# A graph network's third layer as one loop: turned projections, run maxima by two scans a group, exponents spread by a head matrix

## The diff under test

The relation layer writes its finished rows, in the order of their records, by one plain DMA a group into a new DRAM tensor `xc`, and scatters only the first tile of each group to the output. `attention_scores` and the third layer's `attention_sums` become one loop, `attention_layer`, over the 10 groups: it gathers source and target rows from `xc`; its projections have features on partitions and edges along the row ([128, 500]); the score of a head is a product with a 0/1 head matrix; the maximum of a run is found by a forward and a backward scan within the group, with a carry that is rescaled from group to group; the exponents of 8 heads are spread to 128 partitions by a product with the transposed head matrix; the finished rows go to `xc` by a plain DMA. The 60 scatters of the relation layer that were left out (six a group) are done in this loop, from rows loaded back from `xc`. The fourth layer gathers from `xc`, adds the third layer's row on VectorE, and stores without accumulation. Three index columns are added where the edge records are made. The diff, cut to its core:

```diff
+            for t in steps:
+                sp.wait_ge(rows_ready, t.g * 2 + 2)
+                sp.dma_start(rows_of(xc, t.g, G, TE), C.x_own[:, t.g * G:(t.g + 1) * G, :]).then_inc(kept, 16)
+            sp.wait_ge(kept, 16 * NG)
...
             def store(t):
                 pool.wait_ge(rows_ready, t.g * 2 + 2)
                 pool.sem_inc(passed, 1)
-                for j in range(G):
-                    i = t.g * G + j
-                    pool.indirect_dma_start(out[:, :], IOA(C.put[:, i:i + 1], 0), C.x_own[:, i, :], None,
-                                            bounds_check=N - 1, oob_is_err=False).then_inc(put, 16)
+                i = t.g * G
+                pool.indirect_dma_start(out[:, :], IOA(C.put[:, i:i + 1], 0), C.x_own[:, i, :], None,
+                                        bounds_check=N - 1, oob_is_err=False).then_inc(put, 16)
...
-def attention_scores(nc, K, A, V, out):
+def attention_layer(nc, K, A, V, C, xc, out):
...
+            def load_spare(t):
...
+                for k in range(2):
+                    at = (2 * t + k) * GE + TE
+                    sp.dma_start(spare[:, k, :, :], xc[at:at + GE - TE, :].rearrange("(j p) d -> p j d", p=TE)) \
+                        .then_inc(spare_in, 16)
+            def store(t):
+                sp.wait_ge(x3_ready, 2 * t + 2)
+                sp.dma_start(rows_of(xc[2 * E:3 * E, :], t, G, TE), x3[:, t % 2, :, :]).then_inc(x3_out[t % 2], 16)
+            load_spare(0)
+            for t in range(NG):
+                if t >= 2:
+                    store(t - 2)
+                if t + 1 < NG:
+                    load_spare(t + 1)
...
+            def fetch_dst(t):
+                if t >= DB:
+                    pool.wait_ge(x3_ready, 2 * (t - DB) + 2)
                 pool.sem_inc(passed, 1)
                 for j in range(G):
...
+                    pool.indirect_dma_start(x_dst[:, t % DB, j, :], None, xc[0:2 * E, :], IOA(V["at_dst"][:, i:i + 1], 0),
+                                            bounds_check=2 * E - 1, oob_is_err=False).then_inc(x_dst_in[t % DB], 16)
+            def fetch_src(t):
+                if t >= 2:
+                    pool.wait_ge(shifted, 2 * (t - 2) + 2)
+                pool.sem_inc(passed, 1)
+                for j in range(G):
+                    i = t * G + j
+                    pool.indirect_dma_start(x_src[:, t % 2, j, :], None, xc[0:2 * E, :], IOA(V["at_src"][:, i:i + 1], 0),
+                                            bounds_check=2 * E - 1, oob_is_err=False).then_inc(x_src_in[t % 2], 16)
+            def put_spare(t):
+                pool.wait_ge(spare_in, 32 * t + 32)
+                pool.sem_inc(passed, 1)
+                for k in range(2):
+                    for j in range(1, G):
+                        i = (2 * t + k) * G + j
+                        pool.indirect_dma_start(out[:, :], IOA(C.put[:, i:i + 1], 0), spare[:, k, j - 1, :], None,
+                                                bounds_check=N - 1, oob_is_err=False).then_inc(spare_put, 16)
...
+            for t in (1, 2):
+                fetch_dst(t)
+                fetch_src(t)
+            for t in range(NG):
+                put_spare(t)
+                if t + 3 < NG:
+                    fetch_src(t + 3)
+                    fetch_dst(t + 3)
...
+            def products(t):
+                for c in range(DC):
+                    dve.wait_ge(enc_ready, 2 * t + c + 1)
+                    dve.wait_ge(dst_mm, 2 * t + c + 1)
+                    dve.wait_ge(s_mm, t)
+                    dve.scalar_tensor_tensor(out=prod[:, c, :], in0=enc[:, c, :], scalar=a_dst[:, c:c + 1],
+                                             in1=p_dst[c][:, 0:GE], op0=ALU.add, op1=ALU.mult).then_inc(enc_scaled, 1)
+                for c in range(DC):
+                    dve.wait_ge(proj_kept, 2 * t + c + 1)
+                    dve.wait_ge(enc_scaled, 2 * t + c + 1)
+                    dve.scalar_tensor_tensor(out=prod[:, c, :], in0=proj[:, t % 2, c, :], scalar=a_src[:, c:c + 1],
+                                             in1=prod[:, c, :], op0=ALU.mult, op1=ALU.add).then_inc(prod_ready, 1)
+            def weigh(t):
+                b = t % 2
+                same = K["same"][:, t * GE:(t + 1) * GE]
+                for c in range(DC):
+                    dve.wait_ge(wide_ready, 2 * t + c + 1)
+                    dve.wait_ge(run_ready, 2 * t + 2)
+                    dve.tensor_tensor(m[:, c, :], proj[:, b, c, :], wide[:, c, 0:GE], ALU.mult).then_inc(m_ready, 1)
+                dve.tensor_tensor(run_old[:, :], run[:, 1 - b, :, GE - 1], wide[:, :, GE], ALU.mult) \
+                   .then_inc(run_old_ready, 1)
+                dve.wait_ge(run_old_ready, t + 1)
+                if t >= 2:
+                    dve.wait_ge(back_mm, 2 * (t - 2) + 2)
+                for c in range(DC):
+                    dve.wait_ge(m_ready, 2 * t + c + 1)
+                    dve.tensor_tensor_scan(run[:, b, c, :], same, m[:, c, :], run_old[:, c:c + 1], ALU.mult, ALU.add) \
+                       .then_inc(run_ready, 1)
...
+            def add_up(t, q):
+                b = t % 2
+                half = x3[:, b, 2 * q:2 * q + 2, :]
+                dve.wait_ge(back_mm, 2 * t + q + 1)
+                dve.wait_ge(share_ready, t + 1)
+                if t >= 2:
+                    dve.wait_ge(x3_out[b], 16 * (t // 2))
+                dve.tensor_tensor(half.rearrange("p t (h d) -> p t h d", h=NHEAD),
+                                  p_r[:, :, :].rearrange("p t (h d) -> p t h d", h=NHEAD),
+                                  share[:, b, 2 * q:2 * q + 2, :].unsqueeze(3).to_broadcast([TE, 2, NHEAD, DH]),
+                                  ALU.mult).then_inc(row_scaled, 1)
+                dve.wait_ge(row_scaled, 2 * t + q + 1)
+                dve.tensor_tensor(half, x_dst[:, t % DB, 2 * q:2 * q + 2, :], half, ALU.add).then_inc(x3_ready, 1)
+            def softmax(t):
+                b = t % 2
+                dve.wait_ge(raw_ready, t + 1)
+                dve.wait_ge(less_ready, t)
+                dve.scalar_tensor_tensor(out=score[:, :], in0=raw[:, :], scalar=0.2, in1=raw[:, :], op0=ALU.mult,
+                                         op1=ALU.max).then_inc(score_ready, 1)
+                dve.wait_ge(score_ready, t + 1)
+                dve.wait_ge(fence_ready, t + 2)
+                dve.wait_ge(most_ready, t + 1)
+                dve.tensor_tensor_scan(upto[:, :], fence[:, b, 0:GE], score[:, :], most[:, 1 - b, GE - 1:GE], ALU.add,
+                                       ALU.max).then_inc(upto_ready, 1)
+                dve.wait_ge(upto_ready, t + 1)
+                dve.tensor_tensor_scan(most[:, b, ::-1], fence[:, b, GE:0:-1], upto[:, ::-1], NEG, ALU.add, ALU.max) \
+                   .then_inc(most_ready, 1)
+                dve.wait_ge(most_ready, t + 2)
+                dve.wait_ge(ex_ready, t)
+                dve.tensor_scalar(less[:, GE:GE + 1], most[:, 1 - b, GE - 1:GE], most[:, b, 0:1], 0.0, ALU.subtract,
+                                  ALU.min)
+                dve.tensor_tensor(less[:, 0:GE], score[:, :], most[:, b, :], ALU.subtract).then_inc(less_ready, 1)
+            def sums(t):
+                b = t % 2
+                dve.wait_ge(ex_ready, t + 1)
+                dve.wait_ge(den_ready, t + 1)
+                dve.tensor_tensor(den_old[:, :], den[:, 1 - b, GE - 1:GE], ex[:, b, GE:GE + 1], ALU.mult) \
+                   .then_inc(old_ready, 1)
+                dve.wait_ge(old_ready, t + 1)
+                dve.tensor_tensor_scan(den[:, b, :], K["same"][0:NHEAD, t * GE:(t + 1) * GE], ex[:, b, 0:GE],
+                                       den_old[:, 0:1], ALU.mult, ALU.add).then_inc(den_ready, 1)
...
+            for t in range(NG + 2):
+                if t >= 2:
+                    add_up(t - 2, 0)
+                if t < NG:
+                    products(t)
+                if t >= 2:
+                    add_up(t - 2, 1)
+                if 1 <= t <= NG:
+                    weigh(t - 1)
+                    shares(t - 1)
+                if t + 2 < NG:
+                    shift(t + 2)
+                if t < NG:
+                    softmax(t)
+                if t + 2 < NG:
+                    norm.scales(dve, t + 2, t % 2)
+                if t < NG:
+                    sums(t)
...
+            def spread(t, c):
+                act.wait_ge(ex_spread, 2 * t + c + 1)
+                if t >= 1:
+                    act.wait_ge(run_old_ready, t)
+                act.copy(wide[:, c, :], p_src[:, 0:GE + 1]).then_inc(wide_ready, 1)
...
+            for t in range(NG):
+                if t + 1 < NG:
+                    border(t + 1)
+                for c in range(DC):
+                    encode(t, c)
+                    project(t, c)
+                if t >= 1:
+                    spread(t - 1, 0)
+                if t + 1 < NG:
+                    attributes(t + 1)
+                    keep_turned(t + 1, 0)
```

(277 more changed lines are left out.)

323 lines of the change are left out of this document (125 added, 198 removed).

## The computation

```python
def L1(x, edge_index, rel, weight, bias, alpha):        # relation layer
    w = alpha[rel, 0]; support = x @ weight; row, col = edge_index
    out = segment_sum(w[:, None] * support[col], row) + segment_sum(w[:, None] * support[row], col)
    return out + bias

def L2(x, W, a_src, a_dst, edge_W, edge_b, bias, edge_attr, edge_index):   # 8 heads of 32
    h = (x @ W.T).reshape(n, 8, 32); h_src, h_dst = h[src], h[dst]
    alpha = einsum('ehd,hd->eh', h_src, a_src) + einsum('ehd,hd->eh', h_dst, a_dst)
    alpha = alpha + sum(relu(edge_attr @ edge_W.T + edge_b).reshape(-1, 8, 32) * h_dst, -1)
    alpha = where(alpha >= 0, alpha, 0.2 * alpha)
    ex = exp(alpha - segment_max(alpha, dst)[dst])
    attn = ex / maximum(segment_sum(ex, dst)[dst], 1e-10)
    return segment_sum(h_src * attn[..., None], dst).reshape(n, 256) + bias

def L3(h, adj, direction, W_forward, W_reverse, attn_forward):             # 4 heads of 64
    messages = (h @ W_forward.T)[src] * direction[:, 0:1] + (h @ W_reverse.T)[src] * direction[:, 1:2]
    s = leaky_relu(einsum('ef,hf->eh', messages, attn_forward[0]), 0.2)
    e = exp(s - s.max(axis=0)); norm = e / (segment_sum(e, dst)[dst] + 1e-10)
    return stack([segment_sum(messages * norm[:, k:k + 1], dst) for k in range(4)], 1).reshape(n, -1)

for layer in (L0, L1, L2, L3):
    x = x + layer(relu(layernorm(x)), ...)
```

## The kernel as it stood

| | us |
|---|---|
| median of 3 runs (lowest to highest) | 1763.4 (1757.96 to 1767.44) |
| the profiled execution's own time | 1763.31 |
| its span in the trace | 1761.5 |
| relation layer, first gather to last scatter (GpSimd timeline) | 911.9 to 1175.7 |
| `attention_scores`, up to GpSimd's first instruction of the next stage | 1181.5 to 1403.6 |
| `attention_sums` of the third layer | 1403.6 to 1548.2 |
| `message_scores` | 1548.2 to 1640.3 |
| `attention_sums` of the fourth layer | 1640.3 to 1761.5 |

### Its profile

One profiled execution on the slowest core, in us unless ns is written; L12 is line 12 of the kernel. 1 busy time (PEld: TensorE's weight loads), 2 busy tenths in 40 slices (PEclk: granted clock), 3 DMA queues, 4 the chain that ended last, 5 costly groups with the idle time before them and its releaser, 6 DMA issues. The chain is left out here.

```text
span 1761.5 us, 18644 instructions
## 1 busy us (share of the span) xinstructions
PE 1301.8 (74%) x5238; PEld 947.0 (54%) x5238; DVE 951.8 (54%) x2599; ACT 512.3 (29%) x1055; POOL 1088.7 (62%) x781
## 2 busy tenths in 40 slices
PE   6975994999989999999926666635989744336542
PEld 4754772666566666666625554523656544235542
DVE  6846874444544444444317766634666585424663
ACT  2422432333233333333303222202444300036200
POOL 7308656885087626887258888866665028855387
PEclk8997996999989999999967877775777855657665
DMA  8965433554435576666233222222222004422144
GB/s 269 273 178 124 63 33 94 145 145 144 143 99 146 146 146 191 197 194 196 93 86 75 70 70 72 72 59 70 50 60 55 0 8 44 48 64 61 14 44 47
DMA packets 153914, 180.08 MB, mean 102 GB/s; under 512 B 90846, under 2 KB 109656, under 8 KB 153856
## 3 DMA queue, kind: packets, MB, share of 16 engines
q0 software_dynamic: 108352, 64.71, 20.4%
q1 hardware_dynamic: 42990, 108.40, 20.0%
q10 hardware_dynamic: 2514, 6.30, 1.0%
HBM read 94.36 MB, written 88.01 MB: 104 GB/s over the span
## 5 line engine op out<-in xcount | busy, mean ns | idle before, releaser
L1235 PE MATMUL nn_p_o<-nn_w,nn_hid 128*128 128x256 f32 x1248 | 281.8, 384 | 10.0 <-ACT nn_hid L1168 10.0
L1217 PE MATMUL nn_p_h<-nn_h_t,nn_w 128*128 128x512 f32 (+1 forms) x640 | 278.6, 588 | 0.9 <-DVE nn_h_t L1129 0.9
L1235 PEld LDWEIGHTS nn_p_o<-nn_w,nn_hid 128*128 128x128 f32 x1248 | 235.4, 191 | 48.9 <-issue 17.1
L2061 POOL DMA_INDIRECT out_x<-a_rows,a_idx x80 | 176.1, 2201 | 76.8 <-issue 75.6
L1217 PEld LDWEIGHTS nn_p_h<-nn_h_t,nn_w 128*128 128x128 f32 x640 | 121.4, 192 | 135.4 <-issue 133.4
L341 POOL DMA_INDIRECT rec_by_node<-rc_rec,rc_rank x80 | 99.9, 1248 | 91.1 <-DVE rc_rank L334 58.4
L1554 POOL DMA_INDIRECT as_x<-out_x,as_idx x80 | 112.2, 1403 | 63.8 <-issue 34.7
L1103 POOL DMA_INDIRECT so_x_own<-agg,so_own x80 | 108.0, 1350 | 66.7 <-issue 66.4
L634 POOL DMA_INDIRECT agg<-em_rows,em_put_idx x40 | 82.0, 2050 | 95.2 <-issue 88.4
L1144 DVE TENSOR_TENSOR nn_x<-nn_x,nn_p_o 128x512 f32<-128x512 f32 x80 | 54.9, 687 | 145.9 <-PE nn_p_o L1235 141.7
L277 POOL DMA_INDIRECT rc_got<-node_table,rc_idx x80 | 109.6, 1370 | 27.0 <-issue 26.0
(11 more groups left out here) (262 smaller groups left out, 2542.1 us busy)
## 6 DMA issues: line engine op xcount, KB each, us to landing
agg<-nn_x SPq DMA_DIRECT2D x5, 4000.0 KB, 52.5
nn_x<-in_x SPq DMA_DIRECT2D x39, 512.0 KB, 5.4
nn_agg<-agg SPq DMA_DIRECT2D x39, 512.0 KB, 6.9
agg<-nn_x SPq DMA_DIRECT2D x39, 512.0 KB, 3.0
out_x<-nn_x SPq DMA_DIRECT2D x39, 512.0 KB, 7.5
em_ef_t<-in_edge_attr_t ACTq DMA_DIRECT2D x10, 500.0 KB, 10.0
rc_got<-node_table,rc_idx POOLq DMA_INDIRECT x80, 3.5
rec_by_node<-rc_rec,rc_rank POOLq DMA_INDIRECT x80
```

What stands on the lines that cost most here:

```text
L1217: mm = pe.matmul(p_h[k][:, 0:n], w1[:, c, k * P:(k + 1) * P], h_t[:, b, c, 0:n], start=(c == 0), stop=(c == DC - 1))
L1235: mm = pe.matmul(p_o[c][:, jj, :], hid[:, b, k, j * P:(j + 1) * P], w2[:, k, :], start=(k == 0), stop=(k == HC - 1))
L2061: pool.indirect_dma_start(out[:, :], IOA(idx[:, b, j:j + 1], 0), rows[:, b, j, :], None, bounds_check=N - 1, oob_is_err=False, compute_op= ...
```

## Measured

Faster: a run takes 3.1% less time than it did.

| | before, us | after, us |
|---|---|---|
| median (lowest to highest of 4 runs) | 1762.8 (1757.96 to 1767.44) | 1705.95 (1702.22 to 1717.78) |
| profiled execution, its span | 1763.31, 1761.5 | 1717.78, 1715.8 |
| relation layer, first gather to last scatter | 263.8 | 225.5 |
| third layer, from there to the next stage's first gather | 372.5 | 376.8 |
| `message_scores` | 92.1 | 94.3 |

The ratio is 0.9689, with a 95% interval from 0.9634 to 0.9744: 57 us faster. The profiled execution was the longest of the four, so its stages account for 46 us. Of these the relation layer gives 38 and the last stage 17; the third layer, which was rewritten, takes 4 us more than before, `message_scores` 2 more, and the relation layer starts 3 us later.

A forecast was written before the change was run, and what follows sets the result against it. GpSimd's descriptors were taken to fill the relation layer, VectorE to pace it afterwards, and nearly equal VectorE and GpSimd plus waits to set the new loop: 1763 - 40 - 57 - 12 + 6 = 1660 us, range 1615 to 1715.

The forecast's parts named there:

- Relation layer: 40 us less: Relation layer: moving 60 of 80 scatters frees GpSimd of about 100 us, VectorE's 10.0 us round then paces; 40 us off.
- Last stage: 12 us less: Last stage: plain stores at 1.33 + 0.34 us replace accumulating ones at 2.2 + 0.96; VectorE then paces; 12 us less.
- Third layer: 57 us less: Third layer, 367 us before: ten rounds of about 27 us plus some 40 of filling and draining make 310, 57 less.
- VectorE about 21 us a round: Third layer's new loop: scans, half-row passes, shift, statistics and score operations take VectorE about 21 us a group; GpSimd 23.
- Waits stretch the round to 27 us: Third layer's new loop: VectorE and GpSimd nearly equal, TensorE close behind; waits should stretch the round to about 27 us.
- the ring: Third layer's loop, theory in the experiments' forecasts: in-order waits among engines set the 33.0 us round; both reorderings give 25 to 28.
- Two more clearings of semaphores and barriers cost about 6 us: Whole kernel: two more clearings of semaphores and barriers add about 6 us to the sum.
- counter-case: Third layer: in-order waits pass between VectorE, ScalarE, TensorE without overlap; round 45 us, layer 490, kernel about 1840; slower 0.04.

## Afterwards

### Why the prediction was right in sum and wrong in one term

The forecast was 1660 us, with a range from 1615 to 1715; 1706 us was measured, faster as forecast. The gain is 57 us where 103 were forecast: the range held because it was wide, not because the sum came out. The main cause of the gain is that GpSimd's indirect DMA calls were moved or made cheaper in the two stages that they paced, and not the new loop that gives the change its name: with the 60 scatters put back alone the kernel took 37.5 us longer, with the last stage's stores accumulating again 22.0 us longer, which together is a little more than the whole gain.

- *Relation layer: 40 us less, because GpSimd's indirect calls fill the stage; then VectorE's own round of 10 us sets the pace.* Right: it went from 263.8 to 225.5 us. VectorE's wait for gathered rows fell from 42.3 to 3.9 us, and its rounds take about 10 us, in which it is busy for some 8 and waits for TensorE and ScalarE. With all 80 scatters put back there the kernel took 1743.5 us instead of 1706, the stage 262.6, and that wait 37.0.
- *Last stage: 12 us less, because plain stores are cheaper than accumulating ones.* Right in mechanism, a little small: 121.2 to 104.4 us. With the stores accumulating again, the additions on VectorE kept, the stage took 125.2 us and the kernel 1728. The forecast priced GpSimd's calls, at 2.2 + 0.96 us, and did not count VectorE's wait for the landing, 30.3 us before and 8.2 after. The 0.96 us was misread: of the 27.8 us that GpSimd stood idle before its stores in that stage, 15.9 came ahead of the first one, and between two calls there were 0.30. That VectorE then sets the pace, as the forecast went on, is not shown: between 1629.9 and 1700 us it was busy for 60.8 of 70.1 us, GpSimd for 53.1 with pauses of 0.30 between its calls.
- *Third layer: 57 us less, from ten rounds of 27 us and 40 us of filling and draining.* This is the step that failed: the layer gave nothing. Counted as the forecast counts it, from GpSimd's first instruction in the layer, it took 368.5 us in the profiled execution, against 366.7 before and 310 forecast. From the first scan of running maxima to the last, nine rounds took 278.1 us, 30.9 on average and 32.5 when steady, where nine rounds of 27 are 243: 35 us too little. Filling and draining took the other 90.4, where the forecast leaves 67: 23 us too little.
- *VectorE about 21 us a round.* Right: 41.52 us in two rounds. GpSimd was put at 23 us; it was busy for 37.65 us in two rounds, and the round did not change when six of its 14 calls were taken out (33.3 us in the round read, 32.8 on average).
- *Waits stretch the round to 27 us.* This is where most of the size was lost. The number was a guess on top of the busy times; the order of each engine's program, which was in the diff, was not followed through one round. TensorE had the turning-back of an old group (a transpose of its finished sums), which needs VectorE's next step, ahead of the second half's projection, which VectorE needs in that same step; ScalarE had 4.0 us of normalised rows ahead of the copies that TensorE needs in between. Changing ScalarE's order alone gave 1720 us, TensorE's alone 1708 (a single execution), both together 1643 and a steady round of 25.5 us, with the same instructions. Each reordering by itself leaves the other block in the ring. With both the layer, counted in the same way, took 302.7 us: the forecast's 310 was within reach of this loop, but not in the order in which its programs stood.
- *Two more clearings of semaphores and barriers cost about 6 us.* No run measured this by itself.

The Trainium skill states on the page "PSUM — Partial Sum Buffer", section "Engine vs sequencer instructions", that ScalarE, VectorE and GpSimd run strictly first in, first out, and that matrix products start in program order. The trace agrees: for 8.38 us TensorE's projection stood behind a turning-back that was not ready.

The forecast's counter-case, in which the waits pass from engine to engine without overlap, a round takes 45 us and the kernel gets slower (1840 us), had the mechanism right that was met in part: with 32.5 us a round, between its 45 and the forecast's 27, the loop came out about even with the two stages that it replaced.

Of the layer's 368.5 us, 60.7 passed before the first scan and 29.7 after the last; with both orders changed it was 58.8 and 29.7, so the order of the programs is not what filling and draining hang on. In the filling VectorE waited 13.44, 3.23, 2.28 and 5.85 us for the first two groups' gathers.

```profile
1161.32 1.23 DVE L1676 TENSOR_TENSOR al_h<-al_x_dst,al_bias 125x1024 f32<-125x1024 f32 x1 [13.44 <-DMA al_x_dst<-x_by_record,at_dst]
1165.77 1.22 DVE L1678 TENSOR_TENSOR al_h<-al_x_src,al_bias 125x1024 f32<-125x1024 f32 x1 [3.23 <-DMA al_x_src<-x_by_record,at_src]
...
1174.25 1.23 DVE L1676 TENSOR_TENSOR al_h<-al_x_dst,al_bias 125x1024 f32<-125x1024 f32 x1 [2.28 <-DMA al_x_dst<-x_by_record,at_dst]
1181.33 1.23 DVE L1678 TENSOR_TENSOR al_h<-al_x_src,al_bias 125x1024 f32<-125x1024 f32 x1 [5.85 <-DMA al_x_src<-x_by_record,at_src]
```

What the rest of the 90.4 us is made of was not tried.

### What to carry to other kernels

When stages are fused into one software pipeline, the sum of busy times on the fullest engine is only a floor: write down, for each engine, the order of one round, and look for an instruction that waits for a step which itself needs something further down the same program. If two engines have such a block, undoing one of them may show nothing; undo both before judging the idea. And a change can pay by what it moves off a stage's pacing engine, here indirect DMA calls, while its main part pays nothing, so price each stage by itself.

### What the runs showed of the hardware

Four matrix products of one shape, projections of 128x500, took 3.70 us shortly after TensorE's stand of 8.38 us and a wait of 1.68, and 1.94 us later in the same round, after a busy stretch; ahead of the stand they had taken 1.94 too. Busy us by engine, then granted clock, DMA share and GB/s, in these two stretches:

```profile
1317.70:1321.40 3.70, 3.70 (x6) 1.67 (x6) 0.00 (x0) 0.59 (x1) 2.79 (x4) 0.50 0.27 70
1333.90:1335.80 1.90, 1.90 (x6) 0.98 (x6) 1.86 (x5) 0.00 (x0) 0.80 (x1) 1.00 0.57 164
```

The granted clock was 0.50 and 1.00, that is 1.2 and 2.4 GHz. So the stand cost its own length and about 1.8 us more in these four products. The Trainium skill's page "TensorE: Matmul & The Clock Gate", section "What's actually happening", says that the clock follows how busy the engine has been; the trace agrees. An accumulating indirect store of 125 rows took 2.18 to 2.2 us of GpSimd where a plain one took 1.55 in the same stage and 1.23 to 1.33 in the relation layer.
